# Load shapes, load places and score scratch changed in a vision-transformer kernel

**Profile.** How to read it: one execution, slowest core, us unless ns; L and a number is a source line. 1 busy time by engine, 2 the same in 40 slices (tenths; PEclk the granted TensorE clock), 3 DMA queues, 4 the chain that set the end, 5 groups by cost and what they waited for, 6 DMA issues and landing times.

```text
span 1053.7 us, 17173 instructions
## 1 busy us (share of the span) xinstructions
PE 826.9 (78%) x6260; PEld 601.6 (57%) x6261; DVE 669.8 (64%) x1453; ACT 407.9 (39%) x710; POOL 207.1 (20%) x239
## 2 busy tenths in 40 slices
PE   0266999999999999818899445698989966159997
PEld 0143665666666665606767324576677746159997
DVE  1268999999888889326888687356566554313332
ACT  0054554567555565003444356234344332012321
POOL 1011132211123212011010254311121101421111
PEclk9999999999999999957999756558786675569999
DMA  5100000010000000140400000012221220221120
GB/s 147 47 24 16 16 16 16 16 31 17 16 17 16 16 1 16 38 172 29 184 29 29 27 28 28 14 30 34 32 37 29 34 30 1 60 75 53 45 56 9
DMA packets 54365, 40.43 MB, mean 38 GB/s; under 512 B 47035, under 2 KB 50697, under 8 KB 53910
## 3 DMA queue, kind: packets, MB, share of 16 engines
q1 hardware_dynamic: 52099, 35.63, 13.0%
q0 software_dynamic: 1984, 3.85, 1.2%
q10 hardware_dynamic: 228, 0.22, 0.1%
HBM read 31.56 MB, written 12.56 MB: 42 GB/s over the span
## 4 chain that ended last, share of the span: by engine, by line
PE 59%; DVE 16%; DMA 10%; issue 6%; SPq 5%; POOL 2%; ACT 2%; DVEq 0%; POOLq 0%; ACTq 0%
PE psum L566 15%; PE psum L577 6%; PE psum L895 6%; PE psum L646 4%; PE psum L906 4%; DMA rel_scratch<-se 4%; SPq L363 4%; DMA wstem<-in_stem_rows 4%; PE psum L542 3%; PE psum L531 3%; PE psum L795 2%; PE psum L807 2%; PE psum L652 2%; POOL slots_in L508 1%; PE psum L551 1%
## 5 line engine op out<-in xcount | busy, mean ns | idle before, releaser
L566 PE MATMUL psum<-wmapT,hpix 126*96 126x400 f32 x512 | 193.1, 518 | 7.9 <-issue 4.9
L1237 DVE TENSOR_TENSOR wmapT<-wmapT,tentx 126x800 f32<-126x800 f32 (+1 forms) x128 | 147.6, 1153 | 6.5 <-DVE wmapT L1228 0.5
L566 PEld LDWEIGHTS psum<-wmapT,hpix 126*96 126x96 f32 x512 | 78.6, 165 | 81.2 <-issue 73.8
L957 ACT ACTIVATE wmapT<-pall,pixneg 126x800 f32<-126x800 f32 (+1 forms) x128 | 116.7, 952 | 0.0
L415 POOL PARTITION_BROADCAST pall<-wdcn x16 | 46.4, 2898 | 326.4 <-issue 251.3
L577 PE MATMUL psum<-wdcn,samp 96*104 96x192 f32 (+1 forms) x512 | 87.2, 329 | 3.4 <-DVE samp L1241 3.4
L577 PEld LDWEIGHTS psum<-wdcn,samp 96*104 96x104 f32 (+1 forms) x512 | 82.2, 170 | 6.6 <-DVE samp L1241 5.4
L531 PE MATMUL psum<-wstem,xcol 49*126 49x96 f32 x512 | 41.3, 308 | 54.4 <-DVE wstem L1194 45.2
L1228 DVE TENSOR_SCALAR wmapT<-wmapT 126x800 f32<-126x800 f32 (+1 forms) x128 | 81.9, 640 | 0.9 <-ACT wmapT L957 0.9
L531 PEld LDWEIGHTS psum<-wstem,xcol 49*126 49x126 f32 x512 | 35.6, 212 | 66.3 <-DVE wstem L1194 44.8
L927 ACT ACTIVATE leak<-psum 126x384 f32<-126x384 f32 x64 | 27.9, 488 | 116.2 <-PE psum L531 116.2
(11 more groups left out here) (219 smaller groups left out, 1505.5 us busy)
## 6 DMA issues: line engine op xcount, KB each, us to landing
xcol<-in_xcol SPq DMA_DIRECT2D x32, 189.0 KB, 3.3
w<-in_e_w SPq DMA_DIRECT2D x1, 4656.0 KB
w<-in_e_w SPq DMA_DIRECT2D x1, 4608.0 KB
rel_scratch<-se SPq DMA_DIRECT2D x16, 248.6 KB
slots_in<-in_empty SPq DMA_DIRECT2D x1, 3860.0 KB
xg<-slots_in SPq DMA_DIRECT2D x20, 193.0 KB, 2.4
rel<-rel_scratch SPq DMA_DIRECT2D x64, 31.7 KB
wdcn<-in_dcn_w SPq DMA_DIRECT2D x1, 1152.0 KB
```

The source lines that it names most:

```text
L566: m = mm(samp_ps[b % 2][:C1, 0:TAPS * POS], hpix[t % 3][:, b, k, :], wmapT[t % 2][:, k, b, :, :], start=(k == 0), stop=(k == NK - 1))
L957: nc.scalar.activation(wmapT[t % 2][:n, k, b, :, :], pall[t % 2][:n, 0, b, :, :], ACT.Abs, bias=pixneg[:n, 1 + k:2 + k]).then_inc(absy_rea ...
L1237: v.tensor_tensor(w, w, tentx[:n, b, :, :], ALU.mult).then_inc(map_ready, 1)
```

**Timings so far.**

| what | value |
|---|---|
| profiled execution | 1055.67 us, span 1053.7 us |
| busy PE / DVE / ACT / POOL | 826.9 / 669.8 / 407.9 / 207.1 us |
| 0 to 26 us: PE busy, DMA rate | 0.00 us, 146 GB/s |
| 26 to 45 us: PE busy, DMA rate | 0.00 us, 59 GB/s |
| 45 to 91 us (first stage fills): PE, DVE busy | 24.78, 31.70 us |
| 91 to 440 us (first stage): PE, DVE busy, DMA rate | 342.94, 305.00 us, 17 GB/s |
| 480 to 590 us (first attention): PE busy | 96.82 us |
| 590 to 668 us (feed-forward): PE busy | 36.49 us |
| 668 to 925 us (second attention, routing): PE busy, granted clock | 195.30 us, 0.66 |
| 925 to 1053.7 us (experts): PE busy, granted clock | 114.83 us, 0.94 |

**Reference program.**

```python
h = leaky_relu(batchnorm(conv2d(x, stem_w, stem_b, 4), bn1_g, bn1_b, bn1_m, bn1_v))
offset = conv2d(h, off_w, off_b, 4)
h = deform_conv(h, offset, dcn_w, dcn_b)          # bilinear samples, 16 taps
h = leaky_relu(batchnorm(h, bn2_g, bn2_b, bn2_m, bn2_v))
h = concatenate([cls_tok, tokens(h)], axis=1)     # (64, 26, 192)
...
q = _layer_norm(q) * SCALE; k = _layer_norm(k)    # per head, 12 heads of 16
h = h + softmax(q @ k.T) @ v @ proj_weight.T      # first attention
h = h + quantised_ffn(_layernorm(h))              # 768 hidden, 4-bit steps
...
rel_scores = einsum('bhtd,tsd->bhts', q, rel_pos_emb[clip(s - t, -16, 16) + 16])
attn = softmax((attn_scores + rel_scores) * scale)
h = h + (attn @ v) @ out_w.T + out_b              # second attention
...
routes = argmax(softmax(xt @ Ws + bs))
y = gelu(xt @ W1[e] + b1[e]) @ W2[e] + b2[e]      # expert e of each token
h = h + y[routes] * prob_max
```

**Change tried.**

- First batch norm and stem weights come in 128 rows in place of 113, the second batch norm in 128 in place of 97; attention and expert weights of 97 rows come as 96 rows and one row.
- The attention weights are issued after the positions of tile 4, the slot fill after those of tile 8; the expert weights come expert by expert, each after two more tiles of the first attention.
- The scratch of the second attention holds whole rows (12 heads of 26 + 51 values), written in one piece for each token, and read with the same shift.
- The folding of the second batch norm moves into the first call of the tile body, the scaling of the taps ahead of the second; TensorE waits for it just before its first use. The second half of a tile's stem product moves to the next call of the body, with matching moves on ACT and DVE. The centring of the first attention's weights runs after tile 10.

```diff
         clsmat = sb("clsmat", [TT, D], scope=tk)
-        wstem = sb("wstem", [64 + 49, C1], scope=tk)
-        bn1 = sb("bn1", [64 + 49, 4, C1], scope=tk)
-        inv1 = sb("inv1", [64 + 49, C1], scope=tk)
-        shift1 = sb("shift1", [64 + 49, C1], scope=tk)
+        wstem = sb("wstem", [128, C1], scope=tk)
+        bn1 = sb("bn1", [128, 4, C1], scope=tk)
+        inv1 = sb("inv1", [128, C1], scope=tk)
+        shift1 = sb("shift1", [128, C1], scope=tk)
         woff = sb("woff", [C1, TAPS, 2 * TAPS], scope=tk)
         wdcn = sb("wdcn", [C1 + 1, TAPS, D], scope=tk)
-        bn2 = sb("bn2", [C1 + 1, 5, D], scope=tk)
+        bn2 = sb("bn2", [128, 5, D], scope=tk)
         inv2 = sb("inv2", [C1 + 1, D], scope=tk)
...
                    (tidx, "tidx"), (wr, "router"), (tokid, "tokid")]
-        NW = len(weights)
+        NW = len(weights) + sum(dst.shape[0] == KC + 1 for dst, _ in weights)
+        NMOE = 2 * E + 2
         quant = [(raw1, "f_w1"), (raw2, "f_w2"), (alw1, "f_aw1"), (alw1c, "f_aw1c"), (alw2, "f_aw2"),
...
         NL = len(late) + 2
-        NQ = IPT * (TOK * H * NREL)
+        RW = H * (TOK + NREL)
+        NQ = TT * RW
         scr = nc.dram_tensor("rel_scratch", [NT, NQ], F32).ap()
...
 
+            def load_weights():
+                for dst, name in weights:
+                    src = bcast(name, dst)
+                    if dst.shape[0] == KC + 1:
+                        sp.dma_start(dst[0:KC], src[0:KC]).then_inc(S["wt_in"], 16)
+                        sp.dma_start(dst[KC:KC + 1], src[KC:KC + 1]).then_inc(S["wt_in"], 16)
+                    else:
+                        sp.dma_start(dst[:], src).then_inc(S["wt_in"], 16)
+
             for t in range(NT):
...
                 spread_positions(t)
-            for dst, name in weights:
-                sp.dma_start(dst[:], bcast(name, dst)).then_inc(S["wt_in"], 16)
-
-            sp.dma_start(xs.rearrange("(j p) d -> j p d", p=128),
-                         bass.AP(io["empty"].tensor, 0, [[0, NS], [ROW, 128], [1, ROW]])).then_inc(S["rows_in"], 16)
+                if t == 4:
+                    load_weights()
+                if t == 8:
+                    sp.dma_start(xs.rearrange("(j p) d -> j p d", p=128),
+                                 bass.AP(io["empty"].tensor, 0, [[0, NS], [ROW, 128], [1, ROW]])).then_inc(S["rows_in"], 16)
 
...
                 sp.dma_start(ke[u][:, :, TOK:], io["rel_emb"]).then_inc(S["attn_par"], 16)
-            for dst, name in ((w1, "e_w1"), (w2, "e_w2"), (eb2, "e_b2")):
-                sp.dma_start(dst[:], io[name]).then_inc(S["moe_in"], 16)
+            sp.dma_start(eb2[:], io["e_b2"]).then_inc(S["moe_in"], 16)
+            sp.dma_start(w1[KC:KC + 1], io["e_w1"][KC:KC + 1]).then_inc(S["moe_in"], 16)
+            for e in range(E):
+                sp.wait_ge(S["hattn_ready"], 2 * e + 1)
+                sp.dma_start(w1[0:KC, e, :, :], io["e_w1"][0:KC, e, :, :]).then_inc(S["moe_in"], 16)
+                sp.dma_start(w2[:, e, :, :], io["e_w2"][:, e, :, :]).then_inc(S["moe_in"], 16)
 
...
                     sp.wait_ge(S["se_ready"], t + 1)
-                    sp.dma_start(view(scr[bass.ds(t, 1), :], [[H * NREL, TT], [NREL, H], [1, NREL]], whole=True),
-                                 view(se[u][:], [[TOK + NREL, H], [1, NREL]], TOK)).then_inc(qr_out[u], 16)
+                    sp.dma_start(view(scr[bass.ds(t, 1), :], [[RW, TT], [1, RW]], whole=True),
+                                 view(se[u][:], [[1, RW]])).then_inc(qr_out[u], 16)
                     sp.wait_ge(qr_out[u], 8 * t0 + 16)
...
                         sp.dma_start(rel[u][TOK * i:TOK * i + TOK, :, :],
-                                     view(scr[bass.ds(t, 1), :], [[H * NREL - 1, TOK], [NREL, H], [1, TOK]],
-                                          i * TOK * H * NREL + TOK - 1, whole=True)).then_inc(rel_in[u], 16)
+                                     view(scr[bass.ds(t, 1), :], [[RW - 1, TOK], [TOK + NREL, H], [1, TOK]],
+                                          i * TOK * RW + 2 * TOK - 1, whole=True)).then_inc(rel_in[u], 16)
 
...
                 if new:
+                    stem(f, 1)
+                    if f == 0:
+                        pe.wait_ge(par_in, 16 * NPAR)
                     turn_stem(f, 0)
...
                 if f + 1 < NT:
+                    if f == 0:
+                        pe.wait_ge(ones_ready, 4)
                     stem(f + 1, 0)
                 if old:
+                    if t == 0:
+                        pe.wait_ge(par_ready, 3)
                     dcn(t)
-                if f + 1 < NT:
-                    stem(f + 1, 1)
 
             pe.wait_ge(par_ready, 1)
-            pe.wait_ge(ones_ready, 4)
+            pe.wait_ge(ones_ready, 2)
             stem(0, 0)
-            stem(0, 1)
-            pe.wait_ge(par_in, 16 * NPAR)
             front_and_back(-2)
...
             pe.wait_ge(pool_const, 6)
-            pe.wait_ge(par_ready, 3)
             for t in range(NT):
...
 
-            pe.wait_ge(S["moe_in"], 48)
+            pe.wait_ge(S["moe_in"], 16 * NMOE)
             pe.wait_ge(S["owner_ready"], 1)
...
                     dcn_out(t - 1)
+                if mapped:
+                    distance_x(m, 0)
+                    distance_y(m, 0, 0)
+                    distance_y(m, 0, 1)
                 if new:
...
                 if mapped:
-                    distance_x(m, 0)
-                    for k in range(3):
-                        distance_y(m, 0, k)
+                    distance_y(m, 0, 2)
                 if new:
...
 
-            for u in range(2):
-                for r in range(2):
-                    v.memset(xcol[u][64 * r:64 * r + 1, :, :], 1.0).then_inc(ones_ready, 1)
-
+            for r in range(2):
+                v.memset(xcol[0][64 * r:64 * r + 1, :, :], 1.0).then_inc(ones_ready, 1)
 
             dve.wait_ge(stem_in, 32)
-            n = root(bn1[:, 3, :], inv1[:], bnw[:64 + 49, 0:C1], EPS, bn_pow, 0) + 1
+            n = root(bn1[:, 3, :], inv1[:], bnw[:, 0:C1], EPS, bn_pow, 0) + 1
             v.tensor_tensor(inv1[:], inv1[:], bn1[:, 0, :], ALU.mult).then_inc(bn_pow, 1)
...
                 shift2 = wdcn[C1:C1 + 1, 0, :]
-                n = root(bn2[:, 3, :], inv2[:], bnw[:C1 + 1, :], EPS, bn_pow, n) + 1
-                v.tensor_tensor(inv2[:], inv2[:], bn2[:, 0, :], ALU.mult).then_inc(bn_pow, 1)
+                n = root(bn2[:C1 + 1, 3, :], inv2[:], bnw[:C1 + 1, :], EPS, bn_pow, n) + 1
+                v.tensor_tensor(inv2[:], inv2[:], bn2[:C1 + 1, 0, :], ALU.mult).then_inc(bn_pow, 1)
                 v.tensor_tensor(shift2, bn2[C1:C1 + 1, 4, :], bn2[C1:C1 + 1, 2, :], ALU.subtract).then_inc(fold, 1)
...
                 new, mapped, old = f < NT, 0 <= m < NT, t >= 0
-                if new:
-                    leaky(f, 2)
-                    leaky(f, 3)
                 if t > 0:
...
                     weights_out(m, 0, 1)
+                if new:
+                    leaky(f, 2)
+                    leaky(f, 3)
+                if f == 0:
+                    fold_second(n)
+                    dve.wait_ge(par_in, 16 * NPAR)
                 if old:
...
 
+            def center_heads():
+                dve.wait_ge(S["wt_in"], 16 * NW)
+                cw = S["cw"]
+                wq_ = view(wqkv[0][:], [[3 * D, 2], [DH, 2 * H], [1, DH]])
+                v.tensor_reduce(wmean[:], wq_, AX.X, ALU.add).then_inc(cw, 1)
+                dve.wait_ge(cw, 1)
+                v.tensor_scalar(wmean[:], wmean[:], 1.0 / DH, None, ALU.mult).then_inc(cw, 1)
+                dve.wait_ge(cw, 2)
+                v.tensor_tensor(wq_, wq_, view(wmean[:], [[2 * H, 2], [1, 2 * H], [0, DH]]), ALU.subtract).then_inc(cw, 1)
+
             def quant_constants(part):
...
 
+            for r in range(2):
+                v.memset(xcol[1][64 * r:64 * r + 1, :, :], 1.0).then_inc(ones_ready, 1)
             leaky(0, 0)
             leaky(0, 1)
-            dve.wait_ge(par_in, 16 * NPAR)
             map_and_back(-2)
-            fold_second(n)
+            fold_taps()
             dve.wait_ge(pool_const, 6)
             map_and_back(-1)
-            fold_taps()
             for t in range(NT):
...
                 quant_constants(t)
-
-            dve.wait_ge(S["wt_in"], 16 * NW)
-            cw = S["cw"]
-            wq_ = view(wqkv[0][:], [[3 * D, 2], [DH, 2 * H], [1, DH]])
-            v.tensor_reduce(wmean[:], wq_, AX.X, ALU.add).then_inc(cw, 1)
-            dve.wait_ge(cw, 1)
-            v.tensor_scalar(wmean[:], wmean[:], 1.0 / DH, None, ALU.mult).then_inc(cw, 1)
-            dve.wait_ge(cw, 2)
-            v.tensor_tensor(wq_, wq_, view(wmean[:], [[2 * H, 2], [1, 2 * H], [0, DH]]), ALU.subtract).then_inc(cw, 1)
+                if t == 10:
+                    center_heads()
+
             tokens(NT - 1)
...
             dve.wait_ge(S["owner_ready"], 1)
-            dve.wait_ge(S["moe_in"], 48)
+            dve.wait_ge(S["moe_in"], 16 * NMOE)
 
...
```

(7 more changed lines are left out.)

**Effect.** The kernel now needs 7.8% less time.

The changed kernel takes 972.07 us (median of four runs, 967.89 to 977.98), against 1055.99 us for the kernel before on the same chip: a ratio of 0.9219, 95% interval 0.9155 to 0.9284, 84 us less. The forecast of 1001 us (980 to 1022) had the direction and not the size. Two of the four runs took 975 to 978 us at a mean granted clock of 0.88, the other two 968 to 969 us at 0.89.

The account below looks back on a forecast made before the run. The prediction took the late stem weights to bound the start, TensorE the steady tiles, and waits for shifted scores to slow the second attention. Savings of 34 + 3 + 18 = 55 us from 1056 gave 1001 us, range 980 to 1022.

Parts of the forecast that it names:

- start and fill: From the kernel's start to the first sampling: an earlier stem, less some queueing, plus moved VectorE work, 34 us saved together.
- the end of the first stage: VectorE takes TensorE's last result at 451.80 us, scaled at 448.30 us, behind late weights: 3 us come back.
- the second attention: VectorE waits 42.6 us for shifted scores, 2.7 us per tile; long pieces in the scratch give back 18 us.
- the fill: Stem start to first tile: 6 us lost to queued positions, 4.93 us before the first sampling and VectorE time back; 2 us.
- some 3 us off each round trip: Second attention's score scratch: writing 104 long pieces in place of 1248 short ones shortens each round trip by some 3 us.
- less than half of the wait comes back through TensorE: Second attention: of VectorE's 42.6 us wait for shifted scores, less than half shortens the kernel, 18 us.
- The start: Stem weights in 128 rows in place of 113 land by 8 us; the stem starts near 13 us, 32 us earlier.
- the 6 us charged for the first sampling positions: In the fill, which needs 1.2 MB of tap weights, positions queue behind the quantisation weights, some 6 us lost.
- 146 GB/s: Rate at the start, from 3.8 MB arriving in the first 26 us; the slower case put 4.8 MB at 33 us.
- The rival forecast of a slower kernel: Start gains only 7 us, moved loads hold positions up 10 and 22 us, attention gains nothing: 1081 us; chance of slower 0.03.
- The steady tiles: First stage's tiles are bound by TensorE, 343 of 349 us busy; reordering them gives nothing.

**Why the prediction was wrong.**

The kernel became 84 us faster, ratio 0.9219; the prediction said 55 us, by 34 for start and fill, 3 for the end of the first stage and 18 for the second attention. Direction and places were right; three terms were mis-sized, the second attention (predicted 18 us, 27 in the profiled run), the fill (2 and 9.6) and the end of the first stage (3 and 5.9).

**Main cause.** Two things make most of the gain: loads of 128 or 96 rows at the start, and long pieces in the score scratch. With the stem weights, first and second batch norm back in 113 and 97 rows, the kernel took 1004.19 us, ratio 0.9569, 37 us more by ratio (0.0350 x 1050.3, some 8 us either way), and its first stage ended 36.6 us later. With only the old scratch back, in 204-byte pieces, it took 1000.73 us, ratio 0.9535, 33 us more, as uncertain. The small rest is the fill from the stem to the first tile's result (5.7 us by the earlier folding of the second batch norm and scaling of the taps, 3.9 us by other moves) and the end of the first stage.

**The second attention, predicted 18 us: the main miss.** The prediction took some 3 us off each round trip through the scratch, out of 42.6 us that VectorE waited in all. The step that failed is "less than half of the wait comes back through TensorE". The write did shorten as said, from 6.5 to 7.2 us on the chain of waits to 3.24 us, and VectorE's wait for the shifted scores fell from 42.6 to 8.4 us. But of these 34.2 us the stage gave back 27, some four fifths, since TensorE's clock rose with it. Over the stage the granted clock went from 0.70 to 0.79, and 21.9 of the stage's 27 us are busy time of the same matmuls; only 5.1 us are idle time of TensorE. I had priced the wait at one clock. One of the fastest pairs of tiles in the changed kernel's chain takes 18.05 us (score products start at 703.68 and 721.73 us), where one in the kernel before took 34.9 us (807.48 to 842.35 us). The fast pair's slices of time (start:end and length; TensorE's busy time; granted clock; DMA share; GB/s) are at the full 2.4 GHz:

```profile
709.00:722.00 13.00, 10.64 (x116) 1.00 0.28 50
```

Those of the kernel before are at both levels, 2.4 and 1.2 GHz:

```profile
808.00:822.00 14.00, 11.74 (x135) 1.00 0.24 40
822.00:836.00 14.00, 12.46 (x84) 0.58 0.23 33
```

Not all of the changed kernel's stage runs so: from 683 to 696 us its clock is 0.55. The kernel with each token's row written in 12 pieces, 1001.14 us, shows that it is the number of pieces: 1248 pieces bring back a write of 6.26 us, and from first to last score copy the stage takes 171.6 us, against 150.5 us with 104 pieces and 173.0 us before. The clock is not equal in all runs: with the same long pieces, the kernels that put back only the 113 rows or only the folding of the second batch norm took 141.8 and 141.5 us between these copies, 9 us less than the changed kernel's profiled run. So from the first score copy to the end of the execution the pieces are worth 22 to 33 us: 368.8 and 370.9 us in the two kernels with only the pieces short again, 338.3 to 346.8 in the five with long ones, 374.5 before. That the shorter wait raised the clock is read from kernels that differ in the scratch alone, and from a clock of 0.70 to 0.73 with short pieces and 0.78 to 0.85 with long ones; what TensorE's clock looks at was not tried. The Trainium skill, "TensorE: Matmul & The Clock Gate", section "HAM oscillation — how this bites in real kernels", describes a like loop in a plain matmul kernel: waits for DMA between short bursts of products send the clock to its low level again and again. This case's clock, 0.70 with the longer waits and 0.79 with the shorter, agrees.

**The start, predicted 32 us: right in size, and too simple in cause.** The prediction had the stem's weights land by 8 us and the stem start near 13 us; they landed at 6.3 us and it started at 11.03 us, 34.1 us earlier than before. I took the 113 rows of the stem's own loads (0.22 MB, not the 0.25 MB that I counted) for the cause. With these alone put back the stem starts at 34.40 us, 23.4 us late; with the second batch norm in 97 rows too, at 45.96 us. The second batch norm comes from SyncE's queue, the stem's loads from ScalarE's, and both crawl at mostly 22 to 29 GB/s with under a tenth of the 16 engines busy.

**The fill, predicted 2 us, measured 9.6 us from the stem to the first tile's result.** The step that failed is the 6 us charged for the first sampling positions, which were to queue behind the quantisation weights. They did not queue: the position row took 2.38 us at 25.28 us, as all first loads were in by about 23 us. The gain came from the moves of the work: the folding of the second batch norm and the scaling of the taps, put back alone, cost 5.7 us of it, and with the first loads in 113 and 97 rows again the fill stayed at 61.0 us. The mistake was to take 146 GB/s, the mean of the first 26 us, for the rate of the queue, when it was the mean of full-rate and one-engine stretches; the changed kernel's first 20 us run mostly at 170 to 450 GB/s.

**The end of the stage, predicted 3 us, measured 5.9 us.** The prediction gave back the 3 us by which VectorE came late to the last scaled result, as it waited for the attention weights. They did come back (3.5 us from start to start became 0.37), but not through the earlier issue: with weights and slot fill put back after the last tile, the 97-row weights still as 96 rows and one, the kernel took 970.14 us, and the stretch from the last scaled result to the first tokens 14.9 us, against 14.0 in the changed kernel and 19.9 before. That leaves the 97 rows as the cause, though they were not put back alone: in the kernel before, issues behind those loads were held on SyncE's queue for 16.60 and 12.70 us. The term was short because GpSimd's gap ahead of its first norm also fell, from 10.77 to 7.99 us; why is open. The rival forecast of a slower kernel, loads among the tiles that hold positions up by 10 and 22 us, did not occur: first to last result took 332.5 us before and 332.0 after.

**The steady tiles, predicted no gain since TensorE sets their pace: right**, 0.5 us in 16 tiles.

**What to carry to other kernels.**

Look at the row count of each load as at its bytes: 0.2 MB in 113 rows took 28 us, and 40 us beside 0.4 MB in 97 rows from another queue, while all first loads, some 5 MB, were in by 23 us once these came in 128 rows; pad to 128, or split 97 into 96 and 1. When a round trip through memory lies between two uses of TensorE, count the pieces of the write, and price the wait at both clock levels: the products around it may be paying more than the wait itself. A mean DMA rate over a stretch that holds one-engine loads is no estimate for the rate after they are gone.

**What the runs showed of the hardware.**

A write of 375 KB in 104 pieces landed in 3.2 us, one of nearly the same bytes in 1248 pieces in 6.1 to 6.6 us. In the second attention the same 1376 matmuls cost 178.55 us of TensorE's time before the change and 156.66 us after it, with 3 to 4 us less of DMA in each tile's write; with long pieces, in the kernel that put back the folding of the second batch norm, they cost 145.91 us. And some 5 MB of weights and slot rows, issued among tiles that keep TensorE 98% busy (342 of 350 us), left the time of these tiles at 332.0 us, the same as with the loads behind the last positions.
